# A graph network block: VectorE's steps written out, five PSUM banks for the group sums, accumulates ahead of the masks

## The chip, the core and the metric

One core of one Trainium2 chip (trn2) runs the whole kernel. Its engines are TensorE (PE, matrix products), VectorE (DVE), ScalarE (ACT), GpSimd (POOL) and SyncE (SP, which here issues nearly all transfers); each runs its own instruction stream, and they wait for one another through semaphores. The metric is the device time of one execution in microseconds (us), the median of three runs.

## The reference

A graph has 6,250 nodes with 128 features (x) and 106,250 edges with 96 features each, sorted by target node (dst). For each node the edge rows are averaged, and the result goes through a small network with batch normalisation and a residual layer normalisation:

```python
sums = jax.ops.segment_sum(edge_attr, col, num_segments=n)
cnt = jax.ops.segment_sum(jnp.ones((edge_attr.shape[0], 1), edge_attr.dtype), col, num_segments=n)
e_aggr = sums / jnp.maximum(cnt, 1.0)
h = jnp.concatenate([x, e_aggr, u[batch]], axis=1)   # batch is all zeros
h = h @ W1 + b1
mu, var = jnp.mean(h, axis=0), jnp.mean((h - mu) ** 2, axis=0)
h = (h - mu) * jax.lax.rsqrt(var + BN_EPS) * gamma + beta
h = jax.nn.relu(h) @ W2 + b2
x = _layernorm(x + h, axis=-1)
```

## The kernel before, in words

*The first stage (all edges).* The edges are cut into 208 groups of 512 (4 slots x 128 rows). Since they are sorted, the targets of one group lie within a window of 40 nodes that begins at the group's smallest target, its base. DVE builds a one-hot mask per edge and window position (`one_hots`, line 753; five batches for a step of 17 groups: groups 0 to 3, 4 to 7, 8 to 11, 12 to 15, and 16). PE multiplies the edge rows with the masks: 4 slots x 2 halves for a group (`group`, lines 561 to 570), into a PSUM bank `seg`. A column of ones beside the 96 features gives the counts. DVE then adds the bank's 97 x 40 values into the accumulator `acc` at the group's base (`add_group`, lines 882 to 888). The base is a value read from `base_row` into a register (`bases`, line 875), so the address of the window is known only at run time. Windows of neighbouring groups overlap, so each accumulate waits for the one ahead of it (semaphore `s_acc`), and for PE's sum (`s_seg`).

*Steps.* 17 groups are a step. Step 0 is written out, and steps 1 to 11 (the dense steps) are a hardware loop, `Fori(1, NB)`, with the step number b in a register; on DVE and on PE. So in the loop the counts that `wait_ge` compares with, such as `b * GPB + j + 1`, are worked out by register operations of the sequencer, as are addresses that hang on b; in step 0 they are constants. Four groups remain behind the loop.

*The dense part of a step* lies in between the groups and works on block d = b - 1, 512 nodes, whose sums are complete once five groups of step b are accumulated (`MARGIN`). ACT copies the count row (line 467), which waits for the fifth accumulate of step b. DVE turns it, takes the inverse, turns it back (`block_inverse`, lines 843 to 857, behind accumulates 8, 9 and 10), and multiplies the sums with it (`block_means`, line 863, behind accumulate 11). PE computes the hidden layer in two halves, behind groups 13 and 14: a product with x (line 596), then one with the mean (line 601). ACT moves the result out of `ps_h` (line 456), and DVE takes its statistics (line 870, behind accumulates 15 and 16).

*Order on DVE.* It is written out by hand in `step` (lines 890 to 914). `MAKE_AT` says ahead of which accumulate a batch of masks is made: batch 2 ahead of accumulate 0, batches 3 and 4 ahead of 4, the next step's batch 0 ahead of 9 and its batch 1 ahead of 13. Bases are read at the step's start and then four at a time, ahead of accumulates 2, 6, 10 and 14.

*Banks.* Group j's sum goes to bank `bank_of(j)` (line 51): the first eight groups of a step turn through four banks, the other nine through three of them. PE's group waits until the accumulate of the bank's earlier user is done (`earlier_user`, line 56). A further bank, `ps_nm`, holds all bases at the start (DVE reads them in `local_dst`, lines 739 to 743, to make positions within the windows), and small vectors transposed in step 0 (lines 579 to 591).

*Transfers.* SP loads the edge rows of a step in four parts into `ring`, which has room for one step: a part is asked for when PE is done with the groups that lie there (lines 325 to 337). Between them go a block of x and of its transpose.

*Behind the first stage* the batch statistics are put together, and the last stage (`last_stage`, line 64) does normalisation, second product and layer normalisation per block.

Of the kernel before, what the change touches and what calls it, by code (L numbers as in the profile page):

```python
# [27 lines left out]
AT_CENTRE = (8, 9, 10)  # L28
AT_INVERSE, AT_MEANS, AT_HIDDEN, AT_STATISTICS = (8, 9, 10), 11, (13, 14), (15, 16)
# [3 lines left out]
PEELED = 3  # L33
FIRST = 4
LEAD = 8
CHUNK = 4
BATCHES = [(0, 4), (4, 8), (8, 12), (12, 16), (16, 17)]
MAKE_AT = {0: [(0, 2)], 4: [(0, 3), (0, 4)], 9: [(1, 0)], 13: [(1, 1)]}
MAKE_FIRST = {0: [(0, 1)], 1: [(0, 2)], 4: [(0, 3), (0, 4)], 9: [(1, 0)], 13: [(1, 1)]}
EARLY = 2  # L40
R = F + 1
CNT = F
# [5 lines left out]
assert NG == 2 * PAIRS and 0 < REST <= min(PARTS[0][1], FIRST, LEAD) and ACC_W >= N + W  # L48


def bank_of(j):

    return j % 4 if j < 8 else (j - 8) % 3


def earlier_user(j):

    i = j - 1
    while bank_of(i % GPB) != bank_of(j):
        i -= 1  # L60
    return i

# [36 lines left out]
def gnn_kernel(nc, x, xt, dst_rows, dst_cols, edge, u, w1, b1, gamma, beta, w2, b2, lowest, out):  # L99
    fp32, bf16, i32 = mybir.dt.float32, mybir.dt.bfloat16, mybir.dt.int32  # L100
    ALU, ACT, AX = mybir.AluOpType, mybir.ActivationFunctionType, mybir.AxisListType
    ds = bass.ds

    with ExitStack() as ctx:
# [49 lines left out]
        w1u = sb("w1u", [DU, HID])  # L154
# [22 lines left out]
        act_spare = sb("act_spare", [P, 1])  # L177


        seg = [ctx.enter_context(nc.psum_tensor(f"seg{k}", [P, 512], fp32)) for k in range(4)]  # L180
        ps_ft = ctx.enter_context(nc.psum_tensor("ps_ft", [P, 512], fp32))
        ps_nm = ctx.enter_context(nc.psum_tensor("ps_nm", [P, 512], fp32))
        ps_h = [ctx.enter_context(nc.psum_tensor(f"ps_h{j}", [P, 512], fp32)) for j in range(2)]


# [348 lines left out]
        def _(pe):  # L534
# [26 lines left out]
            def group(b, j):  # L561

                pe.wait_ge(s_oh, b * GPB + j + 1)
                pe.wait_ge(s_acc, b * GPB + earlier_user(j) + 1 + GPB)
                for s in range(SLOTS):
                    streamed = onehot[:, j, s * W:s * W + WM]
                    for a, z in HALVES:
                        ins = pe.matmul(seg[bank_of(j)][a:z, 0:WM], ring_s[j][s][:, a:z], streamed,  # L568
                                        start=s == 0, stop=s == SLOTS - 1)
                ins.then_inc(s_seg, 1)  # L570

# [7 lines left out]
            def transpose_vectors():  # L579

                pe.wait_ge(s_vec, 16 * 5)
                pe.transpose(ps_nm[:, 0:7], vec_rows[:, :], ident[0:7, 0:7]).then_inc(s_vecT, 1)

            def hidden_of_u():

                pe.wait_ge(s_w, 16 * 4)
                pe.wait_ge(s_vecs, 1)
                for j in range(2):
                    ins = pe.matmul(ps_nm[:, 8 + j:9 + j], w1u[:, j * P:(j + 1) * P], vecs[0:DU, 6:7],
                                    start=True, stop=True)  # L590
                ins.then_inc(s_hb, 1)

# [10 lines left out]

            def hidden(d, j):

                pe.wait_ge(s_xT, 16 * d + 16)
                hidden_x(d, j, xT[:, :])
                hidden_e(d, j)
# [7 lines left out]
            def step(b, dense):  # L616
                starts = {a: k for k, (a, _) in enumerate(PARTS)}
                for j in range(0 if dense else EARLY, GPB):
                    if j in starts:

                        pe.wait_ge(s_edge[starts[j]], 16 * b + 16)
                    group(b, j)
                    if not dense:
                        if j == 12:
                            transpose_vectors()
                        if j == 15:
                            hidden_of_u()
# [89 lines left out]
        def _(dve):  # L717
# [83 lines left out]
            def take_vectors():  # L801

                dve.wait_ge(s_vecT, 1)
                dve.tensor_copy(vecs[:, :], ps_nm[:, 0:7]).then_inc(s_vecs, 1)

            def hidden_constant():

                dve.wait_ge(s_vecs, 1)
                dve.wait_ge(s_hb, 1)
                dve.tensor_tensor(hb[:, :], ps_nm[:, 8:10], vecs[:, 0:2], ALU.add).then_inc(s_hbs, 1)  # L810
# [61 lines left out]
            def block_statistics(d, j):  # L872
                statistics(2 * d + j + 1, j, ds(d * NPB, NPB), ds(d, 1))

            def bases(b, a, z):
                row = base_row[0:1, ds(b, 1), a:z].rearrange("o b g -> o (b g)")
                _, vals = nc.values_load_multi_w_load_instructions(  # L877
                    row, engines=[mybir.EngineType.DVE], min_val=0, max_val=N - 1,
                    skip_runtime_bounds_check_because="base_row is clamped to these bounds when it is written")
                return vals  # L880

            def add_group(b, j, at, final=False):

# [3 lines left out]
                ins = dve.tensor_tensor(window, window, seg[bank_of(j)][0:R, 0:W], ALU.add)  # L887
                ins.then_inc(s_final if final else s_acc, 1)

            def step(b, dense):  # L890
                at = bases(b, 0, CHUNK)
                for j in range(GPB):
                    for ahead, batch in (MAKE_AT if dense else MAKE_FIRST).get(j, []):
                        one_hots(b + ahead, batch)
                    if j % CHUNK == CHUNK // 2 and len(at) < GPB:
                        at = at + bases(b, len(at), min(len(at) + CHUNK, GPB))
                    add_group(b, j, at[j])
                    if not dense:
                        if j == 2:

                            dve.wait_ge(s_dcol_rest, 16)
                            local_dst(GPB + FIRST, NG)
                        if j in AT_CENTRE:
                            centre_weights(AT_CENTRE.index(j))
                        if j == 13:
                            dve.wait_ge(s_dloc, 3)
                            take_vectors()
                        continue
                    if j in AT_INVERSE:
                        block_inverse(b - 1, AT_INVERSE.index(j))  # L910
                    if j == AT_MEANS:
                        block_means(b - 1)
                    if j in AT_STATISTICS:
                        block_statistics(b - 1, AT_STATISTICS.index(j))

            with dve.If(fl == 0):
# [147 lines left out]
```

## Time and profile before

| | |
|---|---|
| median of 3 runs | 255.77 us (255.56 to 258.16) |
| profiled execution, its own time | 257.25 us |
| span of its trace | 255.5 us |
| busy: PE, DVE, ACT, POOL | 210.0, 152.0, 79.9, 47.9 us |
| moved by DMA | 52.45 MB |

The trace is of one execution. Its span is the time from the first to the last instruction recorded; the 1.75 us between span and time lie around it. Times of rows are counted from the span's start. A row of a timeline may stand for several instructions of one kind (xN). PE's count in a row has sixteen matmul records for a group. "<-" in brackets says what ended the engine's idle time, as inferred from semaphores. DVEq is DVE's sequencer: its register, load and semaphore instructions, which are not counted as busy.

### The profile page before, as it was taken

To read this page: it belongs to the slowest core of one execution; us is meant where nothing else is said; L and a number is where in the kernel's file an instruction comes from. 1 tells how busy PE (TensorE), PEld (TensorE's weight loads), DVE (VectorE), ACT (ScalarE), POOL (GpSimd) and SP (SyncE) were. 2 spreads that over 40 slices of the span, in tenths; PEclk is the share of its full clock that TensorE was granted. 3 is DMA by queue.
4 is the path that set the end of the run, shared out by engine and by line. 5 is a ranking of instruction groups with operands and counts; after the bars stand their busy time and mean duration, and the time that the engine had idled before them with its cause. 6 is when DMAs were issued, how large, how long until landed. Compare 5 with 4: busy or idle time off the path is not lost.

```text
span 255.5 us, 10067 instructions
## 1 busy us (share of the span) xinstructions
PE 210.0 (82%) x3678; PEld 154.4 (60%) x3679; DVE 152.0 (59%) x502; ACT 79.9 (31%) x224; POOL 47.9 (19%) x51
## 2 busy tenths in 40 slices
PE   5887789798797987979879798798797968899980
PEld 1687747557476574665746648557465455399870
DVE  2776656646757467464784646726746432757783
ACT  2001313232122330322313213233032131589971
POOL 8300303003030030300302103003030040015441
PEclk9689999999999999999999999989999797999995
DMA  5999995849849588495794966838846100003333
GB/s 146 372 355 354 322 304 183 287 154 316 292 127 321 165 263 308 118 363 170 214 304 131 355 218 188 288 136 281 284 137 199 41 8 3 0 1 126 123 123 132
DMA packets 34109, 52.45 MB, mean 205 GB/s; under 512 B 1742, under 2 KB 29256, under 8 KB 34096
## 3 DMA queue, kind: packets, MB, share of 16 engines
q1 hardware_dynamic: 33222, 51.72, 61.1%
q10 hardware_dynamic: 874, 0.55, 0.8%
q8 instruction: 8, 0.13, 0.2%
q14 instruction: 5, 0.04, 0.1%
HBM read 49.07 MB, written 3.20 MB: 205 GB/s over the span
## 4 chain that ended last, share of the span: by engine, by line
PE 41%; DVE 21%; issue 19%; ACT 9%; DVEq 7%; DMA 2%; ACTq 0%
PE seg L568 18%; PE ps_h L601 9%; PE ps_h L596 7%; ACT cnt_rows L467 6%; DVE onehot L759 6%; PE seg L707 5%; DVE acc L887 5%; DVE meanT L863 4%; DVEq L877 3%; DMA D<-in_dst_rows 2%; ACT ring L505 1%; DVE stats L870 1%; DVEq L887 1%; DVEq L885 1%; DVEq L884 1%
## 5 line engine op out<-in xcount | busy, mean ns | idle before, releaser
L568 PE MATMUL seg<-onehot,ring 128*33 128x66 f32 (+1 forms) x3328 | 122.7, 227 | 28.1 <-DVE acc L887 25.4
L568 PEld LDWEIGHTS seg<-onehot,ring 128*33 128x33 f32 (+1 forms) x3328 | 108.5, 126 | 57.2 <-DVE acc L887 36.7
L887 DVE TENSOR_TENSOR acc<-acc,seg 97x40 f32 x208 | 39.6, 190 | 69.9 <-PE seg L568 60.9
L759 DVE TENSOR_TENSOR onehot<-ps_ft,dloc 128x640 f32<-128x640 f32 (+1 forms) x61 | 42.6, 715 | 3.4 <-issue 2.3
L406 POOL TENSOR_TENSOR x_mid<-x_blk,x_mean 128x512 f32<-128x512 f32 x12 | 12.5, 1040 | 170.8 <-ACT x_junk L449 170.8
L456 ACT ACTIVATE hT<-ps_h,hb 128x512 f32 (+1 forms) x24 | 16.5, 688 | 87.3 <-PE ps_h L601 87.3
L467 ACT ACTIVATE cnt_rows<-acc 1x512 f32 x33 | 20.7, 627 | 44.3 <-DVE acc L887 44.1
L601 PE MATMUL ps_h<-meanT,w1e 96*128 96x512 f32 x48 | 27.1, 651 | 1.1
L596 PE MATMUL ps_h<-xT,w1x 128*128 128x512 f32 x44 | 26.1, 677 | 0.0
L707 PE MATMUL seg<-w2c,ring 128*128 128x128 f32 (+1 forms) x196 | 24.1, 279 | 1.1 <-DVE ring L1002 0.7
L707 PEld LDWEIGHTS seg<-w2c,ring 128*128 128x128 f32 (+1 forms) x196 | 22.7, 191 | 2.7 <-issue 2.6
L449 ACT ACTIVATE x_junk<-x_blk 128x128 f32<-128x128 f32 x48 | 14.1, 297 | 23.5 <-DVE hb L810 22.1
L870 DVE BATCH_NORM_STATS2 stats<-hT (+2 forms) x26 | 17.0, 657 | 2.9 <-ACT hT L456 2.4
L601 PEld LDWEIGHTS ps_h<-meanT,w1e 96*128 96x128 f32 x48 | 8.8, 200 | 16.3 <-DVE meanT L863 10.4
L505 ACT ACTIVATE ring<-hT,bn_t,bn_s 128x512 f32 (+2 forms) x25 | 18.0, 773 | 0.9 <-DVE bn_t L995 0.8
L421 POOL TENSOR_TENSOR xc<-y,yrs 128x512 f32 (+1 forms) x11 | 11.4, 1040 | 28.6 <-DVE yrs L1021 28.6
L408 POOL TENSOR_TENSOR xc<-x_mid,b2c 128x512 f32 (+1 forms) x13 | 15.7, 1208 | 2.3 <-POOL x_mid L406 2.2
L1009 DVE TENSOR_TENSOR y<-seg,xc 128x512 f32<-128x512 f32 (+1 forms) x13 | 8.6, 658 | 7.5 <-PE seg L707 7.5
L863 DVE TENSOR_TENSOR meanT<-acc,inv_rows 96x512 f32<-96x512 f32 x11 | 11.9, 1078 | 0.9
L1013 DVE CUSTOM_DVE_ANT_0 ring<-y 128x128 f32<-128x128 f32 (+1 forms) x37 | 9.9, 315 | 0.4
L848 DVE STREAM_TRANSPOSE cntT<-cnt_rows 96x512 f32<-96x512 f32 x11 | 7.8, 707 | 3.4 <-ACT cnt_rows L467 3.4
L538 PE MATMUL ps_h<-warm 128*128 128x512 bf16 x29 | 8.4, 445 | 1.6 <-DVE warm L726 1.5
(99 smaller groups left out, 87.7 us busy)
## 6 DMA issues: line engine op xcount, KB each, us to landing
ring<-in_edge SPq DMA_DIRECT2D x37, 776.0 KB, 4.5
ring<-in_edge SPq DMA_DIRECT2D x12, 970.0 KB, 5.2
x_blk<-in_x SPq DMA_DIRECT2D x12, 256.0 KB, 4.5
out<-xc SPq DMA_DIRECT2D x12, 256.0 KB, 2.0
xT<-in_xt SPq DMA_DIRECT2D x11, 256.0 KB, 4.4
D<-in_dst_rows SPq DMA_DIRECT2D x1, 416.0 KB
dcols<-in_dst_cols SPq DMA_DIRECT2D x1, 374.0 KB, 7.2
xT_end<-in_xt SPq DMA_DIRECT2D x1, 309.0 KB
```

The source lines that it names most:

```text
L408: pool.tensor_tensor(xc[0:n, ds(d * Q, q), :], x_mid[0:n, 0:q, :], b2c[0:n, :].unsqueeze(1).broadcast_to([n, q, DX]), ALU.add).then_inc(s_ ...
L456: act.activation(hT[:, j, at], src, ACT.Identity, bias=hb[:, j:j + 1]).then_inc(s_hs, 1)
L467: ins = act.activation(cnt_rows[k:k + 1, :], acc[CNT:R, ds(d * NPB, NPB)], ACT.Identity)
L505: act.activation(rT[buf][:, j, 0:n * q], hT[:, j, ds(b * NPB, n * q)], ACT.Relu, bias=bn_t[:, j:j + 1], scale=bn_s[:, j:j + 1]).then_inc(s ...
L568: ins = pe.matmul(seg[bank_of(j)][a:z, 0:WM], ring_s[j][s][:, a:z], streamed, start=s == 0, stop=s == SLOTS - 1)
L596: pe.matmul(ps_h[j][:, :], w1x[:, j * P:(j + 1) * P], rows, start=True, stop=False)
L601: pe.matmul(ps_h[j][:, :], w1e[:, j * P:(j + 1) * P], meanT[:, :], start=False, stop=True).then_inc(s_h, 1)
L707: ins = pe.matmul(seg[buf][0:n, k * DX:(k + 1) * DX], rT[buf][:, j, k * n:(k + 1) * n], w2c[:, j, :], start=j == 0, stop=j == 1)
L759: dve.tensor_tensor(dest, nodes, where, ALU.is_equal).then_inc(s_oh, z - a)
L863: dve.tensor_tensor(meanT[:, :].rearrange("f (q p) -> f q p", q=Q), acc[0:F, ds(d * NPB, NPB)].rearrange("f (p q) -> f q p", q=Q), inv_row ...
L870: dve.bn_stats(stats[:, j, slot, :].rearrange("p b k -> p (b k)"), hT[:, j, at]).then_inc(s_st, 1)
L887: ins = dve.tensor_tensor(window, window, seg[bank_of(j)][0:R, 0:W], ALU.add)
```

## The change

On DVE the loop over dense steps becomes a Python loop, so that every step is written out and its waits and block addresses are constants; PE, ACT and SP keep their loops. `MAKE_AT` now names the accumulate behind which a batch of masks is made: batch 2 behind accumulate 0, batches 3 and 4 behind 3 and 4, the next step's batch 0 behind 5 and its batch 1 behind 12. Bases are read behind accumulates 3, 5 and 9, and those of the next step's first four groups behind 12. In step 0 the order is alike (`MAKE_FIRST`; -1 is ahead of accumulate 0). The sums turn through five banks, the fifth being the former `ps_nm`; so PE waits in step 0, ahead of the first group in that bank, until DVE has read the last bases (`s_dloc`), and the small vectors move to `ps_h[0]`, so that the hidden layer waits for their reader (`s_hbs`).

```diff
-MAKE_AT = {0: [(0, 2)], 4: [(0, 3), (0, 4)], 9: [(1, 0)], 13: [(1, 1)]}
-MAKE_FIRST = {0: [(0, 1)], 1: [(0, 2)], 4: [(0, 3), (0, 4)], 9: [(1, 0)], 13: [(1, 1)]}
+MAKE_FIRST = {-1: (0, 1), 0: (0, 2), 3: (0, 3), 4: (0, 4), 5: (1, 0), 12: (1, 1)}
+MAKE_AT = {0: (0, 2), 3: (0, 3), 4: (0, 4), 5: (1, 0), 12: (1, 1)}
+READ_AT = {3: (0, 4, 8), 5: (0, 8, 12), 9: (0, 12, 17), 12: (1, 0, 4)}
+BANKS = [0, 1, 2, 3, 0, 1, 4, 2, 3, 0, 1, 4, 2, 0, 1, 3, 4]
...
-def bank_of(j):
-
-    return j % 4 if j < 8 else (j - 8) % 3
...
-        seg = [ctx.enter_context(nc.psum_tensor(f"seg{k}", [P, 512], fp32)) for k in range(4)]
+        seg = [ctx.enter_context(nc.psum_tensor(f"seg{k}", [P, 512], fp32)) for k in range(5)]
...
-        ps_nm = ctx.enter_context(nc.psum_tensor("ps_nm", [P, 512], fp32))
+        ps_nm = seg[4]
...
-                pe.transpose(ps_nm[:, 0:7], vec_rows[:, :], ident[0:7, 0:7]).then_inc(s_vecT, 1)
+                pe.transpose(ps_h[0][:, 0:7], vec_rows[:, :], ident[0:7, 0:7]).then_inc(s_vecT, 1)
...
             def hidden(d, j):
 
+                pe.wait_ge(s_hbs, 1)
                 pe.wait_ge(s_xT, 16 * d + 16)
...
+                    if not dense and j == BANKS.index(4):
+                        pe.wait_ge(s_dloc, 3)
                     group(b, j)
...
-            def step(b, dense):
-                at = bases(b, 0, CHUNK)
+            def step(b, dense, at):
+                if not dense:
+                    one_hots(b, MAKE_FIRST[-1][1])
+                later = []
                 for j in range(GPB):
-                    for ahead, batch in (MAKE_AT if dense else MAKE_FIRST).get(j, []):
+                    add_group(b, j, at[j])
+                    if not dense and j == 2:
+
+                        dve.wait_ge(s_dcol_rest, 16)
+                        local_dst(GPB + FIRST, NG)
+                    make = (MAKE_AT if dense else MAKE_FIRST).get(j)
+                    if make:
+                        ahead, batch = make
+                        if not dense and (ahead, batch) == (1, 1):
+                            dve.wait_ge(s_dloc, 3)
                         one_hots(b + ahead, batch)
-                    if j % CHUNK == CHUNK // 2 and len(at) < GPB:
-                        at = at + bases(b, len(at), min(len(at) + CHUNK, GPB))
-                    add_group(b, j, at[j])
...
+                    if j in READ_AT:
+                        ahead, a, z = READ_AT[j]
+                        row = bases(b + ahead, a, z)
+                        if ahead:
+                            later = row
+                        else:
+                            at = at + row
+                return later
 
             with dve.If(fl == 0):
-                step(0, False)
+                at = step(0, False, bases(0, 0, 4))
                 hidden_constant()
-                with dve.Fori(1, NB) as b:
-                    step(b, True)
-                at = bases(NB, 0, REST)
+                for b in range(1, NB):
+                    at = step(b, True, at)
                 for j in range(REST):
                     add_group(NB, j, at[j], final=j == REST - 1)
```

## Rows read from the trace of the kernel before

**Rows 1.** Costliest groups: out<-in xcount | busy, mean ns | idle before, releaser.
```profile
L568 PE MATMUL seg<-onehot,ring 128*33 128x66 f32 (+1 forms) x3328 | 122.7, 227 | 28.1 <-DVE acc L887 25.4
```

**Rows 2.** Windows of one step: start:end length, busy per engine, PEclk, DMA share, GB/s.
```profile
62.04:78.40 16.36, 13.90 (x288) 9.98 (x285) 9.99 (x29) 4.43 (x14) 2.31 (x2) 1.00 0.73 241
...
160.20:176.56 16.36, 14.32 (x258) 9.48 (x253) 9.45 (x27) 3.65 (x12) 2.31 (x2) 0.90 0.64 217
```

**Rows 3.** Timeline, DVE, one dense step: start, length (us), line, operation, [idle before].
```profile
123.89 0.52 DVE L887 TENSOR_TENSOR acc<-acc,seg 97x40 f32 x2
125.00 0.53 DVE L887 TENSOR_TENSOR acc<-acc,seg 97x40 f32 x2 [0.58 <-PE seg L568]
125.48 1.06 DVE L759 TENSOR_TENSOR onehot<-ps_ft,dloc 128x640 f32<-128x640 f32 x2
126.45 0.52 DVE L887 TENSOR_TENSOR acc<-acc,seg 97x40 f32 x2
...
128.71 0.71 DVE L848 STREAM_TRANSPOSE cntT<-cnt_rows 96x512 f32<-96x512 f32 x1 [0.31 <-ACT cnt_rows L467]
...
130.06 0.18 DVE L887 TENSOR_TENSOR acc<-acc,seg 97x40 f32 x1
...
130.35 0.25 DVE L853 RECIPROCAL cntT_inv<-cntT 96x16 f32<-96x16 f32 x1
...
131.23 0.70 DVE L856 STREAM_TRANSPOSE inv_rows<-cntT_inv 96x512 f32<-96x512 f32 x1
...
132.09 1.07 DVE L863 TENSOR_TENSOR meanT<-acc,inv_rows 96x512 f32<-96x512 f32 x1
...
137.72 0.20 DVE L887 TENSOR_TENSOR acc<-acc,seg 97x40 f32 x1 [2.21 <-PE seg L568]
137.96 0.70 DVE L870 BATCH_NORM_STATS2 stats<-hT  x1
138.57 0.18 DVE L887 TENSOR_TENSOR acc<-acc,seg 97x40 f32 x1
...
140.22 0.52 DVE L887 TENSOR_TENSOR acc<-acc,seg 97x40 f32 x2
```

**Rows 4.** Timeline, PE, the same step: second hidden product, groups 15 to 3.
```profile
133.22 1.12 PE L601 MATMUL ps_h<-meanT,w1e 96*128 96x512 f32 x2
...
136.80 3.16 PE L568 MATMUL seg<-onehot,ring 128*64 128x66 f32 x96
```

**Rows 5.** DVE's sequencer, lines 877 and 885: count: ns min/median/max, first and last start.
```profile
L877 DVEq TENSOR_LOAD <-base_row x61: 318/343/376, 11.7 to 206.4; - x61
...
L885 DVEq ALU_OP  x187: 40/40/40, 24.8 to 205.8; - x187
...
L885 DVEq EVENT_SEMAPHORE  x21: 21/21/21, 12.2 to 208.1; - x21
```

**Rows 6.** Timeline, DVE, step 0 (counts are constants there).
```profile
12.86 0.19 DVE L887 TENSOR_TENSOR acc<-acc,seg 97x40 f32 x1
12.96 0.82 DVE L759 TENSOR_TENSOR onehot<-ps_ft,dloc 128x640 f32<-128x640 f32 x1
13.70 0.19 DVE L887 TENSOR_TENSOR acc<-acc,seg 97x40 f32 x1
14.08 0.20 DVE L887 TENSOR_TENSOR acc<-acc,seg 97x40 f32 x1 [0.20 <-DVE acc L887]
```

**Rows 7.** DMA: one queue of instructions (packets, MB, share); one issue line (KB, us to landing).
```profile
q8 instruction: 8, 0.13, 0.2%
...
ring<-in_edge SPq DMA_DIRECT2D x12, 970.0 KB, 5.2
```

**Rows 8.** Timeline, DVE, its first turn of the loop.
```profile
30.62 0.71 DVE L848 STREAM_TRANSPOSE cntT<-cnt_rows 96x512 f32<-96x512 f32 x1 [0.30 <-ACT cnt_rows L467]
...
33.14 0.70 DVE L856 STREAM_TRANSPOSE inv_rows<-cntT_inv 96x512 f32<-96x512 f32 x1
```

**Rows 9.** Timeline, PE, its first turn of the loop.
```profile
26.11 3.88 PE L568 MATMUL seg<-onehot,ring 128*64 128x66 f32 x121 [1.28 <-issue]
```

More of the change, by code:

```diff
@@ L35 @@
 LEAD = 8
-CHUNK = 4
 BATCHES = [(0, 4), (4, 8), (8, 12), (12, 16), (16, 17)]
-MAKE_AT = {0: [(0, 2)], 4: [(0, 3), (0, 4)], 9: [(1, 0)], 13: [(1, 1)]}
-MAKE_FIRST = {0: [(0, 1)], 1: [(0, 2)], 4: [(0, 3), (0, 4)], 9: [(1, 0)], 13: [(1, 1)]}
+MAKE_FIRST = {-1: (0, 1), 0: (0, 2), 3: (0, 3), 4: (0, 4), 5: (1, 0), 12: (1, 1)}
+MAKE_AT = {0: (0, 2), 3: (0, 3), 4: (0, 4), 5: (1, 0), 12: (1, 1)}
+READ_AT = {3: (0, 4, 8), 5: (0, 8, 12), 9: (0, 12, 17), 12: (1, 0, 4)}
+BANKS = [0, 1, 2, 3, 0, 1, 4, 2, 3, 0, 1, 4, 2, 0, 1, 3, 4]
 EARLY = 2
@@ L48 @@
 assert NG == 2 * PAIRS and 0 < REST <= min(PARTS[0][1], FIRST, LEAD) and ACC_W >= N + W
-def bank_of(j):
-    return j % 4 if j < 8 else (j - 8) % 3
 def earlier_user(j):
     i = j - 1
-    while bank_of(i % GPB) != bank_of(j):
+    while BANKS[i % GPB] != BANKS[j]:
         i -= 1
@@ L567, in group @@
                     for a, z in HALVES:
-                        ins = pe.matmul(seg[bank_of(j)][a:z, 0:WM], ring_s[j][s][:, a:z], streamed,
+                        ins = pe.matmul(seg[BANKS[j]][a:z, 0:WM], ring_s[j][s][:, a:z], streamed,
                                         start=s == 0, stop=s == SLOTS - 1)
@@ L588, in hidden_of_u @@
                 for j in range(2):
-                    ins = pe.matmul(ps_nm[:, 8 + j:9 + j], w1u[:, j * P:(j + 1) * P], vecs[0:DU, 6:7],
+                    ins = pe.matmul(ps_h[0][:, 8 + j:9 + j], w1u[:, j * P:(j + 1) * P], vecs[0:DU, 6:7],
                                     start=True, stop=True)
@@ L803, in take_vectors @@
                 dve.wait_ge(s_vecT, 1)
-                dve.tensor_copy(vecs[:, :], ps_nm[:, 0:7]).then_inc(s_vecs, 1)
+                dve.tensor_copy(vecs[:, :], ps_h[0][:, 0:7]).then_inc(s_vecs, 1)
             def hidden_constant():
@@ L809, in hidden_constant @@
                 dve.wait_ge(s_hb, 1)
-                dve.tensor_tensor(hb[:, :], ps_nm[:, 8:10], vecs[:, 0:2], ALU.add).then_inc(s_hbs, 1)
+                dve.tensor_tensor(hb[:, :], ps_h[0][:, 8:10], vecs[:, 0:2], ALU.add).then_inc(s_hbs, 1)
             def centre_weights(part):
@@ L886, in add_group @@
                 window = acc[:, ds(at, W)]
-                ins = dve.tensor_tensor(window, window, seg[bank_of(j)][0:R, 0:W], ALU.add)
+                ins = dve.tensor_tensor(window, window, seg[BANKS[j]][0:R, 0:W], ALU.add)
                 ins.then_inc(s_final if final else s_acc, 1)
-            def step(b, dense):
-                at = bases(b, 0, CHUNK)
+            def step(b, dense, at):
+                if not dense:
+                    one_hots(b, MAKE_FIRST[-1][1])
+                later = []
@@ L892, in step @@
                 for j in range(GPB):
-                    for ahead, batch in (MAKE_AT if dense else MAKE_FIRST).get(j, []):
-                        one_hots(b + ahead, batch)
-                    if j % CHUNK == CHUNK // 2 and len(at) < GPB:
-                        at = at + bases(b, len(at), min(len(at) + CHUNK, GPB))
-                    add_group(b, j, at[j])
[L898 to L908, printed above, removed]
@@ L909, in step @@
-                    if j in AT_INVERSE:
+                    add_group(b, j, at[j])
[7 more added lines that the diff above has]
+                            dve.wait_ge(s_dloc, 3)
+                        one_hots(b + ahead, batch)
@@ L910, in step @@
+                    if dense and j in AT_INVERSE:
                         block_inverse(b - 1, AT_INVERSE.index(j))
-                    if j == AT_MEANS:
+                    if dense and j == AT_MEANS:
                         block_means(b - 1)
-                    if j in AT_STATISTICS:
+                    if dense and j in AT_STATISTICS:
                         block_statistics(b - 1, AT_STATISTICS.index(j))
+                    if not dense and j in AT_CENTRE:
+                        centre_weights(AT_CENTRE.index(j))
@@ L916, in _ @@
+                    if not dense and j == 13:
+                        take_vectors()
+                    if j in READ_AT:
[6 more added lines that the diff above has]
+                return later
             with dve.If(fl == 0):
-                step(0, False)
+                at = step(0, False, bases(0, 0, 4))
```

## The prediction

> **What bounds the kernel now.** I read the page's costliest groups first, then the windows cut to one step of the dense loop, then the timelines of VectorE (DVE) and TensorE (PE) over one such step. The page shows the group sums (line 568) as the largest work, and in front of them 28.1 us in which PE waits, 25.4 of it for DVE's accumulates [rows 1]. The windows of 16.36 us hold the same work one after another, one dense step each (there are eleven); in one PE is busy 13.90, DVE 9.99, and the DMA engines 0.73 of the time [rows 2]. No engine is full, so a chain through several engines sets the length.
>
> The chain is read from the starts in [rows 3] and [rows 4]. Below, "add j" is the accumulate of group j (line 887), "mask(k)" a one-hot batch (line 759).
> - Add 0 starts at 123.89. Until the product with the inverse counts (the mean, line 863) ends at 132.09 + 1.07 = 133.16, DVE takes 9.27 us. Inside it lie three masks, eleven more adds, two transposes, a wait for ScalarE's count rows, and two pauses of 0.58 (one shown, 125.00; the other is ahead of add 6). The rows put that pause down to PE, but PE had finished those groups; what lies there is the register load of the next four window positions, 0.343 us [rows 5], and the register operations for the next waits.
> - PE's product with the mean starts at 133.22. Behind it PE does group 14, the other half of the hidden layer and group 15, and add 15 starts at 137.72: 4.56 us after the mean's end.
> - From add 15 to the next add 0 at 140.22 DVE takes 2.50: statistics, add 16, statistics, mask(2) of the next step, with loop and load in between.
>
> 9.27 + 4.56 + 2.50 = 16.33, one step. So DVE's order and its gaps set the time, with PE's 4.56 in the middle. PE's other waits, for banks and masks, lie beside this chain.
>
> **The change part by part.** The new chain is laid out with spacings measured where the code already has constant counts (step 0) and in the loop:
> - add to a large instruction behind it 0.10; mask to the add behind it 0.74; add to add with nothing between 0.38, of which 0.20 is idle [rows 6]. In the loop the same pair is a little closer (two adds in 0.52, so 0.32 or 0.33 apart) [rows 3]: the constant form has an extra semaphore instruction of 0.021 [rows 5] behind the preceding add. So constant counts make bare pairs of adds slower, not faster. This is in the sum.
> - The small mask (160 columns): two masks take 0.97 from the first to the add behind [rows 3], less 0.74, so 0.23.
> - A register load (0.343) behind a mask costs nothing: the sequencer has 0.74 while the mask runs, and load, wait and address operation fit in it. This holds for the loads after adds 3, 5 and 12. The one after add 9 stays exposed behind the reciprocal.
>
> From add 0 at 0: mask(2) 0.10, add 1 0.84, add 2 1.22, add 3 1.60, mask(3) 1.70, add 4 2.44, small mask 2.54, add 5 2.77, mask(0) of the next step 2.87, add 6 3.61, add 7 3.99, add 8 4.37. The transpose could start at 4.47, but needs ScalarE's count rows, which start after add 4. Today the transpose comes 128.71 - 126.45 = 2.26 after add 4 starts, having waited for ScalarE at the end [rows 3], so 2.44 + 2.26 = 4.70. This is what is late next: 0.23 of the gain goes to ScalarE. Add 9 follows 0.61 later (as an add behind statistics does, 137.96 to 138.57), 5.31; reciprocal +0.29, 5.60; second transpose today +0.88, one register operation fewer now, +0.81, 6.41; mean +0.86, 7.27; its end +1.07, **8.34**. Before it was 9.27.
>
> PE's part stays, less about 0.05 for a register operation of 0.040 [rows 5] between PE's end and add 15: **4.51**. From add 15 to add 0: 0.10 + 0.61 + 0.10 + 0.61 = **1.42**, instead of 2.50, as mask(2) and the loads move behind adds. Period 8.34 + 4.51 + 1.42 = **14.27**; gain 2.06 a step, 22.7 in eleven steps.
>
> *The five banks.* Before, group j needed the add three groups back in the second half of a step; now at least four back. PE does a group in 3.16 / 6 = 0.527 [rows 4]. Group 13 begins 14 groups, 7.4 us, after group 15 ended, and add 0 comes 1.42 + 0.15 after that end, so PE reaches group 13 at 5.8 on the scale above; its bank is free with add 9 at 5.5, and this is the tightest one. What PE then waits for is the mean alone, about 1 us a step. Its own floor from one such product to the next is 3.58 (133.22 to 136.80) + 16 x 0.527 + at most 1.12 for the product ahead of it = 13.1, below 14.27. By themselves the banks are worth little: with the old ones group 13 would wait for add 10, whose end is at 6.5, and PE would be ready for the mean at 6.5 + 0.53 + 1.12 = 8.2, still just ahead of 8.34.
>
> *The shared bank and the hidden layer's bank for the vectors.* PE waits in step 0, ahead of group 6, until DVE has subtracted the last window positions, which it does right after add 2. Queued behind it are PE's groups 6 to 16, and DVE's adds behind these; it comes once. The earlier masks there gain about as much. Bounds -1 to +1, value 0. The added wait ahead of each hidden product is met since step 0; PE's queue runs ahead of the array, value 0, within the spacing error below.
>
> *The masks moved earlier* (next step's first four from add 9 to add 5) issue no DMA and pass no queue but DVE's own; their rows are free because add 3 has waited for PE. PE running ahead asks for edge rows sooner, never later. DMA share rises to 0.73 x 16.36 / 14.27 = 0.84; the last part is asked for after group 16 and needed 13 groups later, 6.9 us, against 5.2 us to land for the larger part [rows 7]. Cost 0.
>
> *Straight code.* Eleven bodies are fetched once each instead of one body looped. Bounds: 0, as DVE's first pass through the loop body, code new to it, has the spacing of later passes (30.62 to 33.14 is 2.52; 128.71 to 131.23 is 2.52 as well) [rows 8]; and 1.28 each time a block arrives late, as PE shows on entering its loop [rows 9]. Instructions come in packets of 0.13 MB / 8 = 16 KB [rows 7], so few of these in eleven steps; three late ones would be 3.8. I take 1.0, near the row that is DVE's own. The Trainium skill (Runtime: NRT & Kernel Launch, Instruction fetch mechanics) says that code streams in blocks of 256 instructions, fetched in order ahead of use, that a crossing is mostly hidden, and that a taken branch out of the two resident blocks is what stalls; by it the cost is 0 and the time 231.6. Against the change speaks the Trainium skill (Advanced Engine Details and Errata, ISA Cache): only two such blocks fit, so the loop could stay resident and the written-out steps cannot; at some 75 instructions a step (my count) that is three or four crossings, an estimate of up to 4 x 1.28 = 5.1, and 236.7. [rows 8] agree with the first.
>
> *Clock.* Two of the eleven steps have a mean granted clock of 0.90 [rows 2]: 2 x 0.10 x 16.36 = 3.3 us of a window at 1.2 instead of 2.4 GHz, up to 1.6 us lost in each. The clock falls where PE has idled for accumulates, and most of these 25.4 us [rows 1] go; but a wait for the mean of about 1 us a step remains. Bounds 0 to 3.2 gained; I take 1.5.
>
> **Sum** against the profiled execution, 257.25: 257.25 - 22.7 - 1.5 + 1.0 = 234.05. The median of the runs shown is 255.77, 1.48 below that execution, so **232.6**.
>
> **Rivals.**
> A. *PE sets the step*: 13.1 a step, 3.2 gained, 35.2 in all, so 257.25 - 35.2 - 1.5 + 1.0 - 1.48 = 220.1. For it: PE is busy 13.90 of 16.36. Against it: the mean's chain on DVE alone takes 8.34 by measured spacings, and would have to lose 1.1. Chance 0.03.
> B. *Code arrives late once a step*: 1.28 x 11 = 14.1 instead of 1.0, so 245.7. For it [rows 9], against it [rows 8]. Chance 0.07.
> C. *Slower*: DVE's code fetch queues behind the edge rows, which fill the DMA engines to 0.84, and takes as long as these to land, 5.2 [rows 7], once a step, with nothing resident to run meanwhile: 11 x 5.2 = 57.2, so 288.8. It decides for slower from (255.77 - 231.6) / 11 = 2.2 a step. Against it: 16 KB packets are far too few for one a step. Chance 0.03.
> D. *The change does not do what it says*: the DVE gaps close, but edge rows then land too late and the step stays 16.3, so 255.8. That needs a landing of 6.9 + 2.1 = 9.0 instead of 5.2. Chance 0.05.
>
> **How the numbers follow.** The forecast has 0.82. Its own range: down by clock 1.7, code 1.0, spacings 0.2 a step (2.2) and step 0 (1.0) to 226.7; up by clock 1.5, code 2.8, spacings 0.3 a step (3.3) and step 0 (1.0) to 241.2. I give 226 to 242, which leaves out the rivals, 0.18. A measurement here tells about 1% from no change. Faster by over 1%: forecast, A and B, 0.92; within 1%: D, 0.05; slower: C, 0.03.
>
> **What would show it.** Right: dense steps 14.0 to 14.5 long; the mean ends 8.2 to 8.5 after add 0; the transpose still waits a little for ScalarE; pauses of 0.58 gone; bare pairs of adds 0.38 apart; add 15 to add 0 about 1.4; PE's idle time only ahead of the product with the mean, near 1 us a step. Wrong: PE still idle for accumulates inside the group sums, DVE idle on issue in the middle of a step, edge landings over 7 us, or a granted clock below 1 in most steps.

## The result, and the profile after

| | before | after |
|---|---|---|
| median, same chip, four runs each | 256.95 us (255.56 to 258.16) | 234.45 us (232.66 to 235.54) |
| profiled execution, its own time | 257.25 us | 232.66 us |
| span of its trace | 255.5 us | 230.8 us |
| mean granted clock of PE over the span | 0.956 | 0.988 |

The ratio after to before is 0.912, with a 95% interval of 0.903 to 0.921. The forecast was 232.6 us with a range of 226 to 242. It was made against the profiled execution of before, for which it had 234.05; the profiled execution of after took 232.66, and is the shortest of its four.

The costliest groups, instruction queue and ring transfers of after, to be laid beside [rows 1] and [rows 7]:

```profile
q14 instruction: 10, 0.08, 0.1%
...
L564 PE MATMUL seg<-onehot,ring 128*33 128x66 f32 (+1 forms) x3328 | 108.6, 223 | 9.9 <-DVE acc L886 7.0
...
L597 PE MATMUL ps_h<-meanT,w1e 96*128 96x512 f32 x48 | 25.4, 614 | 11.5 <-DVE meanT L862 11.5
...
ring<-in_edge SPq DMA_DIRECT2D x12, 970.0 KB, 5.8
```

PE's wait ahead of the group sums fell from 28.1 to 9.9 us, and another has come up ahead of the product with the mean: 11.5 us, all of it for DVE's `meanT`, about 1.15 in each of ten steps. So the bound is still DVE's way to the mean, with PE waiting at its end. The edge rows take longer to land than before (5.8 against 5.2 us for the larger part).

DVE after: two rows of its first dense step, which answer to [rows 8], and then one later dense step, which answers to [rows 3] (start, length, line, operation, idle before):

```profile
29.91 0.71 DVE L847 STREAM_TRANSPOSE cntT<-cnt_rows 96x512 f32<-96x512 f32 x1
...
31.87 0.70 DVE L855 STREAM_TRANSPOSE inv_rows<-cntT_inv 96x512 f32<-96x512 f32 x1
...
125.67 0.18 DVE L886 TENSOR_TENSOR acc<-acc,seg 97x40 f32 x1
...
126.50 0.19 DVE L886 TENSOR_TENSOR acc<-acc,seg 97x40 f32 x1
126.89 0.20 DVE L886 TENSOR_TENSOR acc<-acc,seg 97x40 f32 x1 [0.20 <-DVE acc L886]
...
128.13 0.18 DVE L886 TENSOR_TENSOR acc<-acc,seg 97x40 f32 x1
...
130.40 0.71 DVE L847 STREAM_TRANSPOSE cntT<-cnt_rows 96x512 f32<-96x512 f32 x1
...
131.34 0.25 DVE L852 RECIPROCAL cntT_inv<-cntT 96x16 f32<-96x16 f32 x1
132.17 0.20 DVE L886 TENSOR_TENSOR acc<-acc,seg 97x40 f32 x1 [0.57 <-PE seg L564]
132.28 0.70 DVE L855 STREAM_TRANSPOSE inv_rows<-cntT_inv 96x512 f32<-96x512 f32 x1
...
133.01 1.06 DVE L862 TENSOR_TENSOR meanT<-acc,inv_rows 96x512 f32<-96x512 f32 x1
...
138.54 0.20 DVE L886 TENSOR_TENSOR acc<-acc,seg 97x40 f32 x1 [2.33 <-PE seg L564]
...
139.95 0.18 DVE L886 TENSOR_TENSOR acc<-acc,seg 97x40 f32 x1
```

| part of the step | before | forecast | after |
|---|---|---|---|
| add 0 to the mean's end | 9.27 | 8.34 | 133.01 + 1.06 - 125.67 = 8.40 |
| the mean's end to add 15 | 4.56 | 4.51 | 138.54 - 134.07 = 4.47 |
| add 15 to the next add 0 | 2.50 | 1.42 | 139.95 - 138.54 = 1.41 |
| period | 16.33 | 14.27 | 14.28 |

The two pauses of 0.58 are gone and the bare pair at 126.50 and 126.89 is 0.39 apart. One pause of 0.57 is left, at 132.17; the row puts it down to PE's group 10, as the rows of before did with theirs, but PE had finished that group (next fence: group 10 lies inside the block that starts at 123.42). The experiments below come back to it.

PE over the same step and in its first turn of the loop, which answers to [rows 4] and [rows 9]:

```profile
25.76 3.69 PE L564 MATMUL seg<-onehot,ring 128*64 128x66 f32 x120 [0.18 <-issue]
...
123.42 7.36 PE L564 MATMUL seg<-onehot,ring 128*64 128x66 f32 x240
131.24 0.68 PE L564 MATMUL seg<-onehot,ring 128*64 128x66 f32 x16 [0.45 <-DVE acc L886]
131.85 1.13 PE L592 MATMUL ps_h<-xT,w1x 128*128 128x512 f32 x2
134.12 1.12 PE L597 MATMUL ps_h<-meanT,w1e 96*128 96x512 f32 x2 [1.15 <-DVE meanT L862]
```

Fifteen groups run through without a wait, 7.36 / 15 = 0.49 a group. Group 13 waits 0.45 for its bank, and the product waits 1.15 for the mean. The first wait is inside the second: without it PE would wait 1.6 for the mean.

DVE's sequencer in after, which answers to [rows 5] (count: ns min/median/max, first and last start):

```profile
L876 DVEq TENSOR_LOAD <-base_row x49: 336/344/621, 11.8 to 176.5; - x49
...
L884 DVEq EVENT_SEMAPHORE  x208: 21/21/21, 12.3 to 184.2; - x104
```

The 187 register operations behind the waits are gone, and every accumulate now has the semaphore instruction of 21 ns. There are 12 reads fewer, and the longest of them takes 621 ns where before none took more than 376.

Two windows of one step each in after, which answer to [rows 2] (start:end length, busy per engine, PEclk, DMA share, GB/s):

```profile
62.36:77.00 14.64, 12.92 (x281) 9.61 (x281) 9.50 (x31) 4.42 (x13) 2.32 (x2) 1.00 0.79 278
159.30:173.60 14.30, 12.64 (x286) 9.47 (x282) 9.50 (x29) 4.42 (x13) 2.32 (x2) 1.00 0.75 264
```

Both have the full granted clock, 2.4 GHz, where the second window of [rows 2] had a mean of 0.90.

**Where the 24.7 us of span came from**, by the starts of the second hidden product (35.13 to 200.01 over ten periods and 217.01 behind the loop, before; 33.90, 177.33 and 192.37 after): 1.23 up to the first one, 21.45 over the ten periods, 1.96 from the last dense one to the one behind the loop, 0.06 in the rest.

### The profile page after: what moved, and what is told of

Same layout as the page of the kernel before. It is cut to its first block, busy times and chain, and to the rows that moved or that the text cites. A ratio compares the mean times of both kernels' runs of the same rounds, so it can differ in the third digit from the quotient of the medians.

```text
span 230.8 us, 9735 instructions
## 1 busy us (share of the span) xinstructions
PE 194.7 (84%) x3679; PEld 147.5 (64%) x3679; DVE 146.9 (64%) x501; ACT 80.0 (35%) x224; POOL 48.1 (21%) x51
## 4 chain that ended last, share of the span: by engine, by line
PE 41%; issue 17%; DVE 17%; ACT 10%; DVEq 5%; DMA 4%; ACTq 1%
PE seg L564 17%; PE ps_h L597 10%; PE ps_h L592 7%; ACT cnt_rows L463 7%; DVE acc L886 6%; PE seg L706 6%; DVE meanT L862 4%; DMA ring<-in_edge 4%; DVEq L876 3%; ACT ring L501 2%; DVEq L886 1%; DVE cntT_inv L852 1%; DVE ring L1020 1%; ACT ring L509 1%; DVE cntT L850 1%
## 5 line engine op out<-in xcount | busy, mean ns | idle before, releaser
L564 PEld LDWEIGHTS seg<-onehot,ring 128*33 128x33 f32 (+1 forms) x3328 | 101.7, 124 | 30.1 <-DVE acc L886 15.4
L564 PE MATMUL seg<-onehot,ring 128*33 128x66 f32 (+1 forms) x3328 | 108.6, 223 | 9.9 <-DVE acc L886 7.0
L886 DVE TENSOR_TENSOR acc<-acc,seg 97x40 f32 x208 | 38.9, 187 | 57.2 <-PE seg L564 47.9
L758 DVE TENSOR_TENSOR onehot<-ps_ft,dloc 128x640 f32<-128x640 f32 (+1 forms) x61 | 43.9, 719 | 1.5 <-issue 1.5
L402 POOL TENSOR_TENSOR x_mid<-x_blk,x_mean 128x512 f32<-128x512 f32 x12 | 12.5, 1042 | 147.0 <-ACT x_junk L445 147.0
L597 PE MATMUL ps_h<-meanT,w1e 96*128 96x512 f32 x48 | 25.4, 614 | 11.5 <-DVE meanT L862 11.5
L597 PEld LDWEIGHTS ps_h<-meanT,w1e 96*128 96x128 f32 x48 | 8.2, 189 | 26.0 <-DVE meanT L862 20.3
L592 PE MATMUL ps_h<-xT,w1x 128*128 128x512 f32 x44 | 24.8, 645 | 0.0
L869 DVE BATCH_NORM_STATS2 stats<-hT 128x6 f32<-128x512 f32 (+1 forms) x26 | 16.9, 653 | 2.1 <-ACT hT L452 2.1
L417 POOL TENSOR_TENSOR xc<-y,yrs 128x512 f32 (+1 forms) x11 | 11.5, 1041 | 27.6 <-DVE yrs L1028 27.6
L534 PE MATMUL ps_h<-warm 128*128 128x512 bf16 x30 | 9.6, 480 | 1.5 <-DVE warm L725 1.5
L445 ACT ACTIVATION_READ_ACCUMULATOR x_junk<-x_blk 128x1 f32 x48 | 9.0, 188 | 0.0
```

Source lines behind the costliest of these rows:

```text
L445: ins = act.activation(junk[0:src.shape[0], k, :], src[:, k, :], ACT.Identity, scale=1.0 / DX, accum_out=mean[:, k:k + 1])
L564: ins = pe.matmul(seg[BANKS[j]][a:z, 0:WM], ring_s[j][s][:, a:z], streamed, start=s == 0, stop=s == SLOTS - 1)
L592: pe.matmul(ps_h[j][:, :], w1x[:, j * P:(j + 1) * P], rows, start=True, stop=False)
L597: pe.matmul(ps_h[j][:, :], w1e[:, j * P:(j + 1) * P], meanT[:, :], start=False, stop=True).then_inc(s_h, 1)
L758: dve.tensor_tensor(dest, nodes, where, ALU.is_equal).then_inc(s_oh, z - a)
L869: dve.bn_stats(stats[:, j, slot, :].rearrange("p b k -> p (b k)"), hT[:, j, at]).then_inc(s_st, 1)
```

## The experiments

All ratios are to the kernel before on the same chip, three rounds, with 95% intervals. "Step" is the usual distance from one second hidden product to the next. The diffs show the lines that carry a change, not always the whole edit.

**1. Constants alone** (e1_const). Before, with only the dense steps written out:

```diff
-                with dve.Fori(1, NB) as b:
-                    step(b, True)
+                for b in range(1, NB):
+                    step(b, True)
```

> The kernel before, with DVE's dense steps written out and nothing else. Theory (the order on DVE carries the gain): masks and loads stay where they were. Bare pairs of adds go from 0.33 to 0.39, the waits ahead of add 10 and the mean lose 0.18, PE's end to add 15 0.09, and add 15 to add 0 goes from 2.50 to about 2.16: step 16.33 to about 15.8, 5 to 6 us in all, ratio to before about 0.978. Rival (constant counts carry it): step 14.3 to 14.8, ratio 0.91 to 0.93. Second rival (late code): step longer than 16.3, ratio over 1.

Measured: 246.21 us, ratio 0.965 (0.956 to 0.974), step 15.44. One step on DVE:

```profile
135.99 0.19 DVE L887 TENSOR_TENSOR acc<-acc,seg 97x40 f32 x1
...
139.41 0.20 DVE L887 TENSOR_TENSOR acc<-acc,seg 97x40 f32 x1 [0.38 <-PE seg L568]
...
142.34 0.25 DVE L853 RECIPROCAL cntT_inv<-cntT 96x16 f32<-96x16 f32 x1
142.91 0.20 DVE L887 TENSOR_TENSOR acc<-acc,seg 97x40 f32 x1 [0.32 <-issue]
143.02 0.70 DVE L856 STREAM_TRANSPOSE inv_rows<-cntT_inv 96x512 f32<-96x512 f32 x1
...
143.75 1.08 DVE L863 TENSOR_TENSOR meanT<-acc,inv_rows 96x512 f32<-96x512 f32 x1
...
149.30 0.20 DVE L887 TENSOR_TENSOR acc<-acc,seg 97x40 f32 x1 [2.33 <-PE seg L568]
...
151.44 0.19 DVE L887 TENSOR_TENSOR acc<-acc,seg 97x40 f32 x1
```

The three parts are 8.84, 4.47 and 2.14 instead of 9.27, 4.56 and 2.50. With the reads where they were, the pause at 139.41 fell from 0.58 to 0.38, and reciprocal to second transpose from 0.88 to 0.68: a read that stands behind a short instruction shows, but the register operations beside it no longer add to it. That is 0.9 us a step, more than was expected.

**2. Order alone** (e2_order), with the loop and the four banks; **3. banks alone** (e3_banks); **4. all but the banks** (e4_old_banks); **5. all but the constants** (e6_loop). The edits are the parts of the change itself. In 2 and 5 the loop is put back in the kernel after:

```diff
-                for b in range(1, NB):
-                    at = step(b, True, at)
+                with dve.Fori(1, NB) as b:
+                    step(b, True, bases(b, 0, 4))
```

There the first four bases are read at the step's start, so the read behind add 12 is left out, and the four groups behind the loop get a read of their own. In 2 and 4 the old banks are put back too, with `ps_nm` as a bank of its own and without PE's wait for the last window positions:

```diff
-BANKS = [0, 1, 2, 3, 0, 1, 4, 2, 3, 0, 1, 4, 2, 0, 1, 3, 4]
+BANKS = [0, 1, 2, 3, 0, 1, 2, 3, 0, 1, 2, 0, 1, 2, 0, 1, 2]
```

In 3 it is the kernel before that gets the five banks, the shared `ps_nm` and the two waits:

```diff
-    return j % 4 if j < 8 else (j - 8) % 3
+    return BANKS[j]
```

> The new order of masks and loads on DVE alone: the loop stays, with counts in registers, the first four bases are read at the step's start, and the old banks stay. Theory: add 0 to the mean's end 8.3, PE's part 4.56, add 15 to add 0 about 1.75, so a step of 14.6 instead of 16.33: 18 to 19 us in all, ratio about 0.927; PE meets the old banks but is at the mean's product in time. Rival (banks carry it): PE stalls at groups 11 to 13 push the product with the mean back, step 15.3 or more, ratio 0.955 or more. Rival (constants carry it): step over 15.8, ratio over 0.975.

> The kernel before with the five banks alone (old order, loop kept). Theory: the chain runs over DVE and never waited for a bank, so a step stays at 16.3, ratio 0.99 to 1.01, although PE's idle time for adds inside the sums falls well below 25 us and reappears ahead of the product with the mean. Rival (banks carry it): 25 us of PE's idle time go, ratio 0.92 or less.

> The changed kernel with the four old banks and the separate bank for the bases. Theory: group 12 waits for add 9 and group 13 for add 10, so PE is ready for the mean about when it ends: step 14.3 to 14.5, 0 to 2 us more than the changed kernel, ratio to before 0.91 to 0.925. Rival (banks matter): step 15 or more, ratio 0.945 or more.

> The changed kernel with DVE's loop put back (counts in registers; the first four bases read at the step's start): new order and five banks. Theory (register operations and reads are not hidden in the loop, whatever the order, and the banks give nothing): as with the order alone, a step of about 15.3, ratio to before 0.955 to 0.967. Rival (with the banks the loop's extra instructions hide, as the prediction's 14.6 for order alone had it): step 14.6, ratio 0.925 to 0.935.

| constants | order | five banks | time | ratio | step |
|---|---|---|---|---|---|
| yes | | | 246.21 | 0.965 (0.956 to 0.974) | 15.44 |
| | yes | | 245.57 | 0.962 (0.953 to 0.971) | 15.30 |
| | | yes | 253.89 | 0.992 (0.987 to 0.996) | 16.32 |
| yes | yes | | 234.45 | 0.919 (0.912 to 0.926) | 14.30 |
| | yes | yes | 247.32 | 0.973 (0.965 to 0.980) | 15.30 |
| yes | yes | yes | 234.45 | 0.912 (0.903 to 0.921) | 14.28 |

Constants give 0.89 us a step in the old order and 1.00 to 1.02 in the new; order gives 1.03 in the loop and 1.14 with constants; the banks give at most 0.02. The four runs of experiment 5 lie between 244.34 and 248.68 us, so its ratio says less than its step, which is that of experiment 2. Order alone gave less than expected (15.30, not 14.6). That is the step which its rival (the old banks push the product back) had named, but experiment 5 has five banks and the same 15.30, so the banks are not the reason. In the loop the register operations still stand on the path, and the new read of five values makes the way from reciprocal to second transpose longer, 1.13 where before had 0.88:

```profile
139.74 0.25 DVE L850 RECIPROCAL cntT_inv<-cntT 96x16 f32<-96x16 f32 x1
140.75 0.20 DVE L884 TENSOR_TENSOR acc<-acc,seg 97x40 f32 x1 [0.77 <-PE seg L564]
140.87 0.70 DVE L853 STREAM_TRANSPOSE inv_rows<-cntT_inv 96x512 f32<-96x512 f32 x1
```

These are DVE's rows in the kernel with the order alone.

The banks alone bring 0.8% at an unchanged step of 16.32. That trace shows no dense step longer than 16.4 us, where before's trace has two of 16.80 and 17.11, with the stretch of lower granted clock [rows 2] across them; whether that is the whole of the 0.8% was not tried. PE in that kernel:

```profile
124.25 4.82 PE L569 MATMUL seg<-onehot,ring 128*64 128x66 f32 x144 [0.50 <-DVE acc L891]
130.41 0.68 PE L569 MATMUL seg<-onehot,ring 128*64 128x66 f32 x16 [1.33 <-DVE acc L891]
...
133.33 1.13 PE L602 MATMUL ps_h<-meanT,w1e 96*128 96x512 f32 x2 [1.19 <-DVE meanT L867]
```

Waits inside the group sums turn into one for the mean, here 1.19, and nothing ends sooner. Over the whole kernel 19.7 us of the 25.4 [rows 1] stay ahead of the sums, where well below 25 was expected, and 13.0 have come up ahead of the product with the mean. With everything but the banks it is the other way round:

```profile
131.07 0.68 PE L564 MATMUL seg<-onehot,ring 128*64 128x66 f32 x16 [0.16 <-DVE acc L884]
132.24 0.68 PE L564 MATMUL seg<-onehot,ring 128*64 128x66 f32 x16 [0.49 <-DVE acc L884]
...
133.97 1.12 PE L597 MATMUL ps_h<-meanT,w1e 96*128 96x512 f32 x2
```

PE stalls at groups 12 and 13 and reaches the product just when the mean is ready: no wait, and the same step.

**6. No read exposed** (e7_reads). What is left of the way to the mean? The pause of 0.57 ahead of add 10 stands where five values are read behind add 9. Here that read is spread over places with a mask behind which it can hide:

```diff
-READ_AT = {3: (0, 4, 8), 5: (0, 8, 12), 9: (0, 12, 17), 12: (1, 0, 4)}
+READ_AT = {0: [(0, 4, 8)], 3: [(0, 8, 12)], 5: [(0, 12, 16)], 12: [(0, 16, 17), (1, 0, 4)]}
```

> The changed kernel with the read behind the reciprocal moved: bases are read four at a time behind large instructions (after adds 0, 3, 5, and 12), none between the reciprocal and add 10. Theory (a read that nothing hides costs its full time, and that of five values 0.6 instead of 0.34): from the reciprocal to the second transpose 0.35 instead of 0.94, step 14.28 to about 13.7, 6 us less than the changed kernel, ratio to before 0.885 to 0.895. Rival (the read is hidden beside PE or ScalarE and something else ends at the same point): step 14.2, ratio 0.91.

Measured: 226.08 us, ratio 0.888 (0.879 to 0.896), step 13.65; the expected step was 13.7. DVE there:

```profile
127.66 0.25 DVE L852 RECIPROCAL cntT_inv<-cntT 96x16 f32<-96x16 f32 x1
127.83 0.20 DVE L886 TENSOR_TENSOR acc<-acc,seg 97x40 f32 x1
127.94 0.70 DVE L855 STREAM_TRANSPOSE inv_rows<-cntT_inv 96x512 f32<-96x512 f32 x1
```

Reciprocal to second transpose is 0.28 instead of 0.94, and the step is shorter by 0.63.

**7. Four values instead of five** (e10_four). Is it the place of the read or its size?

```diff
-READ_AT = {3: (0, 4, 8), 5: (0, 8, 12), 9: (0, 12, 17), 12: (1, 0, 4)}
+READ_AT = {3: [(0, 4, 8)], 5: [(0, 8, 12)], 9: [(0, 12, 16)], 12: [(0, 16, 17), (1, 0, 4)]}
```

> The kernel after with the read of five values behind add 9 cut to four, and the fifth read behind add 12 with the next step's first four (the number of reads rises from four to five a step, all five starting at multiples of four). Theory (the read of five takes 0.62 us where four take 0.34, and this one stands between the reciprocal and the second transpose, on the way to the mean): reciprocal to second transpose falls from 0.94 to about 0.67 us, the step to 14.0, the time to about 231 us, a ratio near 0.90. Rival (the number of values does not matter there, since the transpose waits for the reciprocal's end anyway): no change, a step of 14.28 and a ratio of 0.912.

Measured: 230.18 us, ratio 0.901 (0.898 to 0.903), step 14.03. DVE, and the reads of its sequencer:

```profile
129.64 0.25 DVE L852 RECIPROCAL cntT_inv<-cntT 96x16 f32<-96x16 f32 x1
130.21 0.20 DVE L886 TENSOR_TENSOR acc<-acc,seg 97x40 f32 x1 [0.32 <-issue]
130.32 0.70 DVE L855 STREAM_TRANSPOSE inv_rows<-cntT_inv 96x512 f32<-96x512 f32 x1
```

```profile
L876 DVEq TENSOR_LOAD <-base_row x61: 317/340/370, 11.7 to 173.8; - x61
```

The longest read is now 370 ns, and the distance is 0.68, 0.26 less than in after. So both count: the size is worth 0.26 of that distance (0.25 of the step), the place the other 0.40 (0.38).

**8. Masks in DVE's pauses** (e5_pauses). DVE still idles twice for PE behind the mean (1.00 and 2.33 in after), while three large masks and the small one stand between adds 0 and 6, on the way to the next mean. Here two of the large ones leave that stretch: the next step's first three batches are made behind adds 12, 13 and 14. The reads move to columns that suit that order, and step 0 is changed alike:

```diff
-MAKE_AT = {0: (0, 2), 3: (0, 3), 4: (0, 4), 5: (1, 0), 12: (1, 1)}
-READ_AT = {3: (0, 4, 8), 5: (0, 8, 12), 9: (0, 12, 17), 12: (1, 0, 4)}
+MAKE_AT = {4: (0, 3), 5: (0, 4), 12: (1, 0), 13: (1, 1), 14: (1, 2)}
+READ_AT = {4: (0, 5, 9), 5: (0, 9, 13), 12: (0, 13, 17), 13: (1, 0, 5)}
```

> The changed kernel with the next step's first three batches of masks (groups 0 to 11) made in DVE's waits for PE, after adds 12, 13 and 14, batch 3 after add 4 and the small one after add 5; reads of bases lie behind masks, none behind the reciprocal. Theory (the chain add 0, mean, second hidden product, add 15, add 0 sets the step): add 0 to the mean's end 6.9 instead of 8.4, the rest as it is, step about 12.8, just above PE's own floor of about 12.4; 16 us less than the changed kernel, ratio to before 0.845 to 0.86. Rival (the edge rows become the bound): DMA share near 1, PE waits for edge rows inside the sums, step 13.5 or more, ratio 0.88 or more.

Measured: 230.59 us, ratio 0.904 (0.898 to 0.909), step 13.88 where 12.8 was expected. The edge rows were not the cause (landing 5.7 us). DVE and its reads:

```profile
129.22 0.20 DVE L886 TENSOR_TENSOR acc<-acc,seg 97x40 f32 x1 [0.30 <-PE seg L564]
...
130.47 0.20 DVE L886 TENSOR_TENSOR acc<-acc,seg 97x40 f32 x1 [0.82 <-PE seg L564]
```

```profile
L876 DVEq TENSOR_LOAD <-base_row x49: 353/962/984, 11.7 to 176.8; - x49
```

Adds 5 and 6 come late by 0.30 and 0.82, behind the reads after adds 4 and 5; the usual read takes 962 ns, though it has four values as before. What is new is that it begins at column 5, 9 or 13.

**9. The same with reads at multiples of four** (e8_aligned), **and 10. that with the old banks** (e9_aligned_old_banks).

```diff
-READ_AT = {4: (0, 5, 9), 5: (0, 9, 13), 12: (0, 13, 17), 13: (1, 0, 5)}
+READ_AT = {4: [(0, 8, 12)], 8: [(0, 12, 16)], 12: [(0, 16, 17)], 13: [(1, 0, 4)], 14: [(1, 4, 8)]}
```

> The kernel after, with the masks made inside VectorE's own pauses as in e5_pauses, but every read of VectorE starting at a multiple of four and at most four values long (reads behind adds 4, 8, 12, 13 and 14). Theory (e5_pauses lost its gain to the three reads that start at other columns and took 0.96 us each, which delayed adds 5 and 6): reads of four at multiples of four are about 0.34 us, they lie inside the pauses, and a step falls to about 12.75 us, near TensorE's 12.4 of products; the time is about 218 us, a ratio of 0.845 to 0.86. Rival (the step of e5_pauses was held by the edge rows' transfers or by the masks coming late for TensorE, whatever the reads): the step stays at 13.5 us or more, and the ratio at 0.88 or more.

> e8_aligned with the four old PSUM banks. Theory (five banks are worth something only where TensorE's group sums are what the next step waits for): if e8_aligned brings the step near TensorE's own 12.4 us, the stalls of groups 12 and 13 on the old banks, 0.65 us in e4_old_banks, no longer disappear in the wait for the mean, and a step is 0.3 to 0.65 us longer than in e8_aligned, 1.5 to 3% of the time. Rival (VectorE still ends last): the same time as e8_aligned within 1%.

Measured: 217.77 us, ratio 0.851 (0.849 to 0.854), step 12.77; with the old banks 218.19 us, 0.855 (0.851 to 0.859), step 12.79. The new order reached what was expected of it, and its longest read took 370 ns. PE over one step, with five banks and then with four:

```profile
128.21 7.83 PE L564 MATMUL seg<-onehot,ring 128*64 128x66 f32 x256
...
137.40 1.12 PE L597 MATMUL ps_h<-meanT,w1e 96*128 96x512 f32 x2 [0.29 <-DVE meanT L862]
```

```profile
127.35 8.15 PE L564 MATMUL seg<-onehot,ring 128*64 128x66 f32 x256
...
136.56 1.12 PE L597 MATMUL ps_h<-meanT,w1e 96*128 96x512 f32 x2
```

That the banks would now be worth something was wrong: the old ones cost 8.15 - 7.83 = 0.32 inside the group sums, and the mean is still 0.29 late with the new ones, so the two are equal within 0.02 a step. Were the mean sooner by 0.3, the five banks would begin to count; this was not tried. The version with five banks beats both kernels: 0.851 of before, and 7% less than after (217.77 against 234.45).

## Why the prediction was right, and which of its steps missed

The forecast (DVE's chain to the mean still sets the step, at 14.27) held; the step was 14.28. By its own steps:

- *The three parts of the chain* came out as forecast, within 0.06 each. Inside the first, two terms were off and nearly made up for each other, which is luck. The first transpose does come 2.27 after add 4 (128.13 to 130.40), as worked out from ScalarE. But reciprocal to second transpose is 0.94, where 0.81 was taken: the read of five values was priced at the 0.343 of the old reads of four, and takes about 0.60. This is one term that was mis-sized; experiments 6 and 7 show it. The other is the constants, which were priced too low: with a read of four the same distance is 0.68 (experiments 1 and 7), and the mean starts 0.73 behind the second transpose, in experiment 1 as in after, where 0.86 was taken.
- *PE's rate.* 0.527 us a group was read from a row that held a gap. It is 0.49, so PE reaches group 13 sooner and stalls for its bank (0.45, forecast 0), which comes free about when it was forecast to (131.24 - 125.67 = 5.57 behind add 0, 5.5 taken); and PE's own floor is not 13.1 but below 12.5, since experiment 9 has a step of 12.77 with 0.29 of it waiting. Neither touched the forecast, because PE waits for the mean behind it. But rival A's 220.1 was too high for a step set by PE.
- *The banks* are worth nothing by themselves, as stated: 14.30 with the old ones, with PE ready just at the mean.
- *Clock.* 1.5 us were taken. Before's ten periods hold 164.88 - 10 x 16.34 = 1.48 us above the usual one, and the dense windows of after keep 1.00. The term had its size.
- *Straight code.* 1.0 us was taken; pauses of 0.72 in all go with it in the dense steps. The queue that grew is q14, from 5 to 10 packets, in just those kernels that have the steps written out. The prediction's 16 KB were read from q8, whose 8 packets did not change; those of q14 have 0.08 MB / 10 = 8 KB. Two periods of after are 0.36 longer than the others (14.64 and 14.65), and in each one accumulate of DVE comes 0.36 late: add 3 at 70.16, idle for 0.56 where 0.20 is usual, and add 15 at 153.18, idle for 2.69 where 2.33 is usual. The rows name PE, but PE had its sum ready as early as in the other steps. PE's own pause in those steps follows later, when it waits for a bank.

```profile
70.16 0.20 DVE L886 TENSOR_TENSOR acc<-acc,seg 97x40 f32 x1 [0.56 <-PE seg L564]
...
153.18 0.20 DVE L886 TENSOR_TENSOR acc<-acc,seg 97x40 f32 x1 [2.69 <-PE seg L564]
```

  A packet of q14 starts 1.6 and 0.7 us behind these two (71.8 and 153.9 in the trace). Experiments 1, 4, 7 and 8 have such a pause in their periods that are 0.36 longer; the kernels with the loop (2, 3 and 5) have no such period behind their first. So the pause goes with written-out code; that it is the fetch of that code was not shown. Of the five packets of q14 in the ten periods of after, the other three go with no longer period. The Trainium skill (Runtime: NRT & Kernel Launch, Instruction fetch mechanics) has code fetched in blocks ahead of use, with crossings mostly hidden; the trace agrees for three of these five packets, and two go with 0.36 each. The 1.28 a step of rival B does not appear. Nor is it a fixed price: PE keeps its loop in after and in experiment 5, and its stall there is 0.18 and 2.08 where [rows 9] have 1.28.
- *Step 0* was valued at 0 within 1 us; 1.23 was gained up to the first hidden product, and that the change did it is not shown. PE's stall in its first turn of the loop fell from 1.28 [rows 9] to 0.18, and a wait of 0.49 for the last window positions was added. That product starts anywhere from 33.52 (experiment 7) to 36.41 (experiment 1) among the kernels here. The mean granted clock of the first 34 us is 0.90 before, 1.00 after and 0.85 in experiment 1, but also 1.00 in experiment 9, where the product stands at 34.67; so the clock is not the whole of it, and the rest was not looked for.
- *Edge rows.* "5.2 to land, cost 0": the landing rose to 5.8, and PE waits for it once, 0.61 in step 1, and not in the step shown. The DMA share is 0.75 to 0.79, not 0.84. Rival D needed 9.0.
- *Rivals.* B, C and D are out by the step alone: 14.28 leaves no room for 1.28, 5.2 or 2.05 more. A is out because PE waits 1.15 for the mean in each step.

The sum came to 23.2 us off the profiled execution and 24.6 were measured. The chain over ten periods brought 21.45 - 1.48 = 20.0 (forecast 10 x 2.06 = 20.6; the two longer periods are 0.72), the clock 1.5, and the two ends of the loop 3.2 where the eleventh period alone was counted, at 2.06. So most of the 1.4 that the sum fell short by is the 1.23 at the start, which it had not claimed. The 1.96 at the other end is not the chain alone either: the mean granted clock there is 0.83 before and 0.89 after.

## What to carry to other kernels

Where a chain through one engine sets the step, lay that engine's instructions out one by one, its register reads included, and ask of each whether it has to stand ahead of the instruction that another engine waits for: moving two masks and the reads off that way was worth 1.5 us a step (14.28 to 12.77), more than the whole order of the change. A pause that the profile puts down to another engine, though that engine was done long before, belongs to the waiting engine itself: here its sequencer's own reads, and twice a pause that comes only with written-out code. And buffers that let an engine run ahead bring nothing while something else that it needs ends later: a wait removed there shows up again in front of the next thing.

## What was not expected of the hardware

A register read's time (`TENSOR_LOAD` on DVE's sequencer) depends on how many values it has and where they begin: four or fewer beginning at a multiple of four took 317 to 383 ns in all kernels, five beginning at column 0 or 12 took 0.59 to 0.64 us, and four beginning at columns 5, 9 and 13 took 0.96 to 0.98 us (experiment 8). Only these cases were run; the reason was not looked for.
